# GpSimd's order in the expert stage of a routed FFN: each tile's scatter-add ahead of the gather for the tile eight further on

## What was changed

In the loop over the 39 tiles the two calls change places. The eight gathers up front, the distance of eight, all waits, buffers and data stay as they are.

```diff
             for i in range(SLOT_TILES):
+                add_rows(i)
                 if i + ahead < SLOT_TILES:
                     gather_rows(i + ahead)
-                add_rows(i)
```

## The computation

```python
scores = softmax(xf @ Wg.T)
expert_weights, expert_indices = top_k(scores, 2)
expert_weights = expert_weights / expert_weights.sum(-1, keepdims=True)
gates = (one_hot(expert_indices, 8) * expert_weights[..., None]).sum(axis=1)
h1 = xf @ W1[e].T + low_rank_1 + b1
h3 = xf @ W3[e].T + low_rank_3 + b3
g = silu(h1) * h3
y_e = g @ W2[e].T + low_rank_2 + b2
out = x + einsum('te,ted->td', gates, y_e)
```

## Baseline

| what | value |
|---|---|
| time, median of 3 runs | 394.94 us (393.19 to 396.55) |
| profiled execution, its own time | 394.06 us |
| span of the profile | 392.3 us |
| TensorE (matmul) busy over the span | 329.1 us (84%) |
| GpSimd busy over the span | 222.7 us (57%) |
| scatter-adds (L549) | 39, median 1588 ns; first starts at 232.3 us, last at 383.4 us |
| gathers (L530) | 39, median 992 ns; last starts at 355.6 us; issue to landing 2.8 / 3.2 / 4.5 us (min, median, max) |
| TensorE busy from 300 to 320 us | 19.02 of 20 us, granted clock 1.00 |

### Profiler output for the unedited kernel

How to read it: one execution, slowest core, us unless ns; L and a number is a source line. 1 busy time by engine, 2 the same in 40 slices (tenths; PEclk the granted TensorE clock), 3 DMA queues, 4 the chain that set the end, 5 groups by cost and what they waited for, 6 DMA issues and landing times.

```text
span 392.3 us, 6898 instructions
## 1 busy us (share of the span) xinstructions
PE 329.1 (84%) x1774; PEld 206.8 (53%) x1775; DVE 274.6 (70%) x636; ACT 144.9 (37%) x267; POOL 222.7 (57%) x232
## 2 busy tenths in 40 slices
PE   0279868999989898997698989989999997999950
PEld 0146345766656675765354455546555564565630
DVE  2587284988788888688973577766677786777730
ACT  1351133545444544532310234343344443443420
POOL 6057335787878676574506224586657467656351
PEclk9988695999999999999577999999999999999995
DMA  7990787972736344199004478999999999989672
GB/s 193 374 350 12 244 290 290 363 242 97 210 76 223 110 170 142 71 324 387 33 2 118 112 112 145 140 154 194 176 158 144 161 141 158 174 137 166 110 95 27
DMA packets 84723, 66.93 MB, mean 171 GB/s; under 512 B 65402, under 2 KB 77450, under 8 KB 83914
## 3 DMA queue, kind: packets, MB, share of 16 engines
q1 hardware_dynamic: 75260, 50.39, 50.6%
q0 software_dynamic: 8768, 14.42, 19.7%
q10 hardware_dynamic: 672, 1.87, 1.5%
HBM read 42.13 MB, written 12.12 MB: 138 GB/s over the span
## 4 chain that ended last, share of the span: by engine, by line
issue 21%; DMA 20%; PE 18%; DVE 16%; POOL 12%; POOLq 6%; ACT 5%; DVEq 1%; SPq 0%; ACTq 0%
DMA out_rows<-region 12%; POOLq L536 5%; POOL region L530 4%; PE bank L1256 4%; PE bank L1268 3%; DMA w_lo<-in_lora 3%; POOL w_lo L446 3%; POOL region L432 2%; DVE region L812 2%; DMA region<-region 2%; POOL out_rows L549 2%; PE bank L1426 2%; DVE region L843 2%; DMA region<-u_rows,region 2%; DVE region L746 1%
## 5 line engine op out<-in xcount | busy, mean ns | idle before, releaser
L1426 PE MATMUL bank<-w_hi,region 128*128 x312 | 100.4, 385 | 7.7 <-issue 5.7
L549 POOL DMA_INDIRECT out_rows<-region x39 | 63.6, 1630 | 59.4 <-ACT region L707 31.6
L446 POOL TENSOR_TENSOR w_lo<-region,w_hi 128x512 f16<-128x512 f32 (+1 forms) x48 | 55.6, 1167 | 20.2 <-ACT w_hi L611 20.1
L1436 PE MATMUL bank<-w_hi,region 128*128 x312 | 57.6, 273 | 5.2 <-DMA region<-region 5.2
L1426 PE MATMUL bank<-w_lo,region 128*128 x156 | 60.1, 385 | 0.0
L530 POOL DMA_INDIRECT region<-u_rows,region x39 | 39.3, 1007 | 29.6 <-issue 23.9
L1426 PEld LDWEIGHTS bank<-w_hi,region 128*128 128x128 f16 x312 | 30.9, 99 | 43.7 <-issue 12.7
L611 ACT CAST w_hi<-region 128x512 f16<-128x512 f32 (+1 forms) x48 | 29.7, 619 | 60.6 <-DVE region L843 60.6
L693 ACT ACTIVATE region<-region 128x512 f32<-128x512 f32 x39 | 24.6, 630 | 69.1 <-DVE region L1159 68.1
L1256 PE MATMUL bank<-region 128*128 128x256 f32 x192 | 48.9, 392 | 0.0
L1436 PE MATMUL bank<-w_lo,region 128*128 x156 | 42.6, 273 | 0.0
(11 more groups left out here) (173 smaller groups left out, 493.6 us busy)
## 6 DMA issues: line engine op xcount, KB each, us to landing
region<-in_W1T SPq DMA_DIRECT2D x8, 512.0 KB, 3.6
region<-in_W3T SPq DMA_DIRECT2D x8, 512.0 KB, 4.1
region<-in_W2T SPq DMA_DIRECT2D x8, 512.0 KB, 4.4
region<-in_biases SPq DMA_DIRECT2D x1, 3840.0 KB, 13.3
u_rows<-region SPq DMA_DIRECT2D x8, 256.0 KB
region<-in_xT SPq DMA_DIRECT2D x1, 1536.0 KB, 13.2
region<-in_x SPq DMA_DIRECT2D x1, 1280.0 KB, 11.2
region<-in_biases SPq DMA_DIRECT2D x1, 1280.0 KB, 9.3
```

The source lines that it names most:

```text
L446: pool.tensor_tensor(w_lo[:, ds(e * WE + h * HALF, HALF)], w_full[h % 3], w_hi[:, ds(e * WE + h * HALF, HALF)], ALU.subtract).then_inc(S.w ...
L549: pool.indirect_dma_start(out, bass.IndirectOffsetOnAxis(ap=slot_rows[:, 1, i:i + 1], axis=0), y_gated[i % 2], None, compute_op=ALU.add).t ...
L1426: last = pe.matmul(bank_[:, :], rowsT[q][:, (part_ + c) * P:(part_ + c + 1) * P], w_[:, ds(at + (w + c * H), H)], start=(n == 0), stop=(n ...
L1436: last = pe.matmul(bank_[:, 0:D], g_[:, t * P:(t + 1) * P], w_[:, ds(at + (2 * DC * H + c * D), D)], start=(n == 0), stop=(n == len(passes ...
```

## On the chip

Slower: a run takes 3.7% more time than it did.

| | before | changed |
|---|---|---|
| median | 394.06 us (392.65 to 396.55, 4 runs) | 409.15 us (406.46 to 410.90, 4 runs) |
| ratio to before | 1 | 1.037 (95% interval 1.0285 to 1.0455) |
| span of the profiled execution | 392.3 us | 406.4 us |
| first and last scatter-add start | 232.3, 383.4 us | 233.8, 397.5 us |

The change made the kernel slower by 3.7%. Of the 14.1 us between the two profiles, 1.6 us lie ahead of the expert stage (the first gather starts at 207.98 us instead of 206.38), before the loop that the change touches; 12.5 us lie between the first and the last add. An execution over 1.5% above its kernel's fastest is left out of the ratios in this document, though not of the medians.

What follows compares the result with a forecast made beforehand. TensorE, nearly full, held the rate at 3.98 us a tile; the swap's three-tile loop takes 4.2. About 7 us for 30 tiles plus 2 to 3 us for waits between experts makes about 10 us: 404 us, 396 to 416.

Steps and rivals of the forecast that it cites:

- one turn of GpSimd later: GpSimd, expert stage: every gather from the ninth on comes about 4 us later, 5.8 us where an add waited.
- a loop from one add over the gather: Expert stage, add i-4 to add i-1: 12.6 us over three tiles, 4.2 us a tile against 3.98; over four, 3.2.
- the price of a turn: Expert stage: 4.2 us a tile in the three-tile loop against 3.98, costing about 7 us for 30 tiles.
- the waits between experts: Adds in the expert stage: these waits no longer hide in the slack and cost 2 to 3 us more in sum.
- the gather up to the issue of turn_g: Part of the three-tile loop, from gather i+4 to SyncE's issue of turn_g(i): 4.4 us.
- from the start of g_high to the add: Last part of the loop: g_high and gated y on ScalarE about 1.2 us, then 0.3 us to the add.
- the landing of the turned g: Part of the loop between SyncE's issue of turn_g and ScalarE's g_high: 4.85 us.
- the link through ScalarE: ScalarE: turn_g(i) leads to g_high(i+2), then gated(i-1) and add i-1, closing the loop over three tiles; ScalarE's wait lengthens from 8.6 us.
- GpSimd's alternation: GpSimd, expert stage: add, 0.3 us later a gather, then the next add; the swap leaves this and only renames the gathers.
- no add has a gather less ahead of it: GpSimd's order in the expert stage: the swap spares no add a gather in front of it.
- 5.8 us for an add that waits for an earlier expert's: GpSimd, 304.01 to 309.79 us: where an add waited for an earlier expert's, the gather's delay is 5.8 us, not about 4.
- The rival of no change: Expert stage: turned g lands sooner than 4.85 us, loop under 3.98, end about 393 us; chance 0.18 for within 1%.

## Review

### Why the direction was right and the cost was put too low

The prediction was 404 us, 396 to 416; measured 409.15 us. It expected some 10 us more, and the two medians lie 15.1 us apart.

**The main cause.** The swap makes every gather from the ninth on one turn of GpSimd later. SyncE turns gathered rows and g in one ordered queue and holds tile i's turn_g behind tile i+4's rows, so a loop from add to add closes over three tiles instead of four. With the changed GpSimd order kept and only turn_g put ahead of turn_rows in SyncE's queue, the kernel took 395.18 us, 0.6% above the kernel before instead of 3.7%. Most of the cost thus hangs on the place of turn_g, not all of it: that order also took the kernel before the change to 389.62 us, so with it the swap still costs some 1.4 to 2%, with intervals that reach from 0.1 to 4%. The Trainium skill, page "DMA: Bandwidth & Descriptors", section "Anatomy of one DMA — SWDGE (gpsimd) path", says that "any semaphore wait happens on the issuing sequencer before dispatch"; the trace agrees, since SyncE's wait for rows (36.9 us before, 60.1 after) is what turn_g stands behind: from 239 us on it was issued 1.3 to 1.7 us after the turn_rows ahead of it, however late that one was.

**The loop, and its length in tiles.** The prediction named a loop from one add over the gather, SyncE's two transposes, ScalarE and the gated y to a later add, 12.6 us long, closed over three tiles after the change and four before. The trace of the changed kernel has it: the mean of the 20 turns that end at the adds of tiles 10 to 29 is 13.5 us. The strongest test is the number of tiles over which the loop closes, since the time a tile should go as the loop's length divided by that number, and stay nearly flat once TensorE's own 3.9 us a tile is longer (12 matmuls 0.216 us apart and 12 that are 0.109 us apart):

| kernel | tiles in the loop | adds of tiles 8 to 30, us a tile | first to last add, us | time, us |
|---|---|---|---|---|
| before, turn_g first | 5 | 4.08 | 146.3 | 389.62 |
| before | 4 | 4.18 | 151.2 | 394.06 |
| changed, turn_g first | 4 | 4.11 | 151.5 | 395.18 |
| changed | 3 | 4.53 | 163.7 | 409.15 |
| changed, gathers seven tiles ahead instead of eight | 2 | 6.37 | 219.7 | 463.1 (one run) |

The times come from several sessions, in which the kernel before had medians of 394.06 to 397.13 us. Two kernels with different orders on two engines but the same loop length agree within 0.6%. The forecast of 469 us for two tiles met 463.1 us, and the turn measured there, 12.7 us over two tiles, is close to the 12.6 us of the prediction. The table is not quite flat above three tiles: from five to four the stage still grows by 4.9 us, which no run explains.

**The step that was mis-sized** is the price of a turn. It was summed from single rows to 12.6 us, 4.2 us a tile, and set against 3.98 us a tile: 7 us over 30 tiles, and 2 to 3 us for the waits between experts. Measured over those 20 turns, the gather up to the issue of turn_g took 5.1 us instead of 4.4, and from the start of g_high to the add it was 1.8 us instead of 1.5; the landing of the turned g up to g_high took 4.7 us, a little under the 4.85 that it was put at. So it is the stretch from the gather to turn_g that was too short in the sum. Between the adds of tiles 8 and 30 a tile took 4.53 us against 4.18 before, 7.8 us in all; the first eight tiles took 3.6 us more and the last eight 1.1 us more, which makes the 12.5 us. The waits between experts did not grow: the adds waited 11.2 us for earlier adds to land, 18.7 us before. So the loop was put at 7 us and made nearly all of the 12.5; that 404 us came as near as it did is in part luck, since the term for the waits had no counterpart. The other 1.6 us between the two profiles lie ahead of the stage.

**The step that was too narrow** is the link through ScalarE. The prediction let the loop close only where ScalarE waits until the g of two tiles earlier has been turned and its buffer is free. With a third buffer that wait disappeared from the trace, and the kernel still took 405.99 us, 3.0% above the kernel before. A late turned g also holds TensorE: in the kernel before, each of nine loads of the experts' numbers began 0.1 to 0.8 us ahead of the second layer's first matmul in front of it; in the changed kernel six of the nine began only after it, up to 1.5 us later, since TensorE's sequencer comes to the load only when it has passed the wait for the turned g in front of that second layer. TensorE stood still 16.3 us ahead of every fourth tile's first layer instead of 8.3, and its clock fell behind two of these stretches (groups longer than at full clock: 7.5 us instead of 2.7).

Taken alone, the register load is not the cause: with the register load left out, the changed kernel took 407.03 us and the kernel before 392.71 us, and TensorE waited 22.3 us ahead of second layers instead. But it belongs to the second link. With the third buffer and no load together the add-to-add stretch fell from 163.7 to 153.1 us, beside 151.2 in the kernel before, where either edit alone left it at 161.5 or more; two of the four executions took 397.0 and 397.2 us, 0.7% above the kernel before, the other two 403.4 and 403.7. VectorE loads experts' numbers too (21 loads, 1.3 us in the median), and these stand five times in the changed kernel's chain; no run left them out.

**What was right.** No instruction went away, GpSimd's alternation stayed, and nothing was gained. One sentence was wrong without harm: the prediction said that no add has a gather less ahead of it, but counted from the start every add has one less (i+8 instead of i+9 ahead of add i); directly ahead of the adds there is a gather as before. Its 5.8 us for an add that waits for an earlier expert's was read from a row whose releaser is only "issue", so the row does not show that wait. The rival of no change, in which turned g lands soon enough and the slack takes up the delay, did not come about, though turned g did land sooner than 4.85 us, as that rival has it (3.9 us in the median): over four tiles 13.5 us would be 3.4 us a tile, under TensorE's 3.9, but over three it is 4.5.

### What to carry to other kernels

Where two engines feed each other through ordered queues, swapping two calls can be a change by one of the prefetch distance (how many tiles ahead data are fetched): write the loop from a result back to the request that it allows, count the tiles over which it closes, and compare length over count with the bound engine's time per tile. A queue that carries both an early stage's loads and a late stage's transfers should issue first what the nearest consumer waits for. When a wait is taken away and the time stays, look where the same wait has gone before calling it innocent; when gaps appear on the busiest engine, take away what stands in them before calling it the cause; and where two links may carry the same delay, take away both, since either alone can keep the time up.

### What the hardware showed that was not expected

The load of up to seven experts' numbers into TensorE's registers took 2.1 us in the median before and 2.5 us after the change, 3.2 us at most. The kernel before, then the changed one (count, ns min/median/max, first and last start):

```profile
L282 PEldq TENSOR_LOAD <-region x11: 567/2092/3175, 209.6 to 372.7; - x11
...
L282 PEldq TENSOR_LOAD <-region x11: 803/2467/2962, 211.2 to 387.6; - x11
```

What of it shows as idle time depends on when it begins. The load that began at 241.96 us in the kernel before, 0.8 us ahead of the second layer in front of it, left a gap of 0.1 us; the one that began at 246.47 us in the changed kernel, as that second layer's last matmul ended, left 3.3 us.

The granted clock was 1.00, the full level of 2.4 GHz, from 218 to 378 us in the kernel before. In the changed kernel it fell behind the idle stretch of 246 to 250 us (0.50 from 250 to 254) and once more behind a gap of 2.6 us that ended at 340 us (0.68 from 342 to 346), so that the matmuls next after these two waits ran at the lower level of 1.2 GHz. The Trainium skill, page "TensorE: Matmul & The Clock Gate", section "HAM oscillation — how this bites in real kernels", describes waits for DMA between bursts of matmuls that bring the clock down anew each time. The trace agrees in part: the clock fell behind these two idle stretches, in which a register load stood and not a wait for DMA, and it did not fall behind the other seven gaps ahead of every fourth first layer.
